# A cross-attention kernel: another order of GpSimd's work, and the last batch's gamma and beta on VectorE

### What does this kernel compute?

```python
q = hidden_state @ Wq + bq
k = encoder_hidden_state @ Wk + bk
v = encoder_hidden_state @ Wv + bv
scores = jnp.einsum('bkgld,bksd->bkgls', q, k) * scale
scores = scores + encoder_attention_mask[:, :, None, :, :]
attn = jax.nn.softmax(scores, axis=-1)
out = jnp.einsum('bkgls,bksd->bkgld', attn, v)
out = out.transpose(0, 3, 1, 2, 4).reshape(b, l, H)
out = out @ Wo + bo
x = out + hidden_state
mu = jnp.mean(x, axis=-1, keepdims=True)
var = jnp.var(x, axis=-1, keepdims=True)
return (x - mu) * jax.lax.rsqrt(var + EPS) * gamma + beta
```

### What was edited?

GpSimd's c1 stands first in beat 0, ahead of attn0. The bias addition to the residual goes from beat 11 to beat 3, and factors (of the layer norm) to the head of beat 8. TensorE's fourth chunk of the first output half, y0.3, goes from beat 13 to beat 15, and y1.0 to y1.2 move up. VectorE's add0 goes from beat 15 to beat 0 of the next step. Gamma and beta of the last batch are applied by VectorE, at the end of its last step.

```diff
@@ PE_WORK
-           ("q3.0", -7), ("q3.1", -7), ("y0.0", 26), ("y0.1", 27), ("y0.2", 27), ("mturn2", 12), ("y0.3", 29), ("y1.0", 29),
-           ("y1.1", 30), ("y1.2", 31), ("y1.3", 31)]
+           ("q3.0", -7), ("q3.1", -7), ("y0.0", 26), ("y0.1", 27), ("y0.2", 27), ("mturn2", 12), ("y1.0", 29), ("y1.1", 29),
+           ("y1.2", 30), ("y0.3", 31), ("y1.3", 31)]
@@ DVE_WORK
-DVE_WORK = [("top3", 16), ("turn1", 17), ("add1", 33), ("scale1", 18), ("back1", 19), ("stats0", 35), ("top0", 4),
+DVE_WORK = [("top3", 16), ("add0", 32), ("turn1", 17), ("add1", 33), ("scale1", 18), ("back1", 19), ("stats0", 35), ("top0", 4),
             ("turn2", 21), ("scale2", 22), ("back2", 23), ("stats1", 39), ("top1", 8), ("turn3", 25),
-            ("scale3", 26), ("back3", 27), ("top2", 12), ("turn0", 13), ("scale0", 14), ("back0", 15), ("add0", 31)]
+            ("scale3", 26), ("back3", 27), ("top2", 12), ("turn0", 13), ("scale0", 14), ("back0", 15)]
@@ POOL_WORK
-POOL_WORK = [("attn0", 16), ("mlow3", 16), ("c1", -16), ("x0", -15), ("x1", -14), ("attn1", 20), ("mlow0", 4), ("k", -12),
-             ("attn2", 24), ("mlow1", 8), ("q0", -8), ("factors", 40), ("q1", -7), ("gamma0", 42), ("q2", -5), ("bias", 27),
-             ("attn3", 28), ("mlow2", 12), ("q3", -4),
-             ("gamma1", 45), ("c0", -17)]
+POOL_WORK = [("c1", -16), ("attn0", 16), ("mlow3", 16), ("x0", -15), ("x1", -14), ("bias", 19), ("attn1", 20), ("mlow0", 4),
+             ("k", -12), ("factors", 40), ("attn2", 24), ("mlow1", 8), ("q0", -8), ("q1", -7), ("gamma0", 42), ("q2", -5),
+             ("attn3", 28), ("mlow2", 12), ("q3", -4), ("gamma1", 45), ("c0", -17)]
@@ GpSimd, task
-                if name in ("gamma0", "gamma1"):
+                if name in ("gamma0", "gamma1") and not (isinstance(b, int) and b == NB - 1):
                     gamma_beta(b, int(name[5]))
@@ VectorE, step
+                if isinstance(t, int) and t == NB:
+
+                    dve.wait_ge(rows_in, 48)
+                    for n in range(LT * (NB - 1) + 1, LT * NB + 1):
+                        lt = (n - 1) % LT
+                        dve.wait_ge(normed_act, n)
+                        nc.vector.tensor_tensor(normed[:, lt, :], normed[:, lt, :], gamma_row[:, :], ALU.mult).then_inc(gamma_done, 1)
+                        dve.wait_ge(gamma_done, n)
+                        nc.vector.tensor_tensor(normed[:, lt, :], normed[:, lt, :], beta_row[:, :], ALU.add).then_inc(out_ready, 1)
```

### What did one profiled run look like?

One profiled execution on the slowest core, in us unless ns is written; L12 is line 12 of the kernel. 1 busy time (PEld: TensorE's weight loads), 2 busy tenths in 40 slices (PEclk: granted clock), 3 DMA queues, 4 the chain that ended last, 5 costly groups with the idle time before them and its releaser, 6 DMA issues.

```text
span 728.1 us, 12082 instructions
## 1 busy us (share of the span) xinstructions
PE 629.1 (86%) x3746; PEld 341.2 (47%) x3746; DVE 492.5 (68%) x687; ACT 421.2 (58%) x679; POOL 345.5 (47%) x429
## 2 busy tenths in 40 slices
PE   2368898989999899989999898989999999987862
PEld 2344454545454545545454554545454545532322
DVE  2536577868767776867767677868767776878721
ACT  4215475666746575666647575756747575655530
POOL 5214334372727355371737355471737355443354
PEclk9659899999999999999999999999999999998965
DMA  8783527172644536162644527271634535170101
GB/s 304 224 242 106 169 68 204 37 185 96 166 135 124 159 96 203 58 175 81 159 140 124 159 87 212 66 182 65 168 131 124 161 100 143 45 197 3 57 4 58
DMA packets 58850, 95.05 MB, mean 131 GB/s; under 512 B 14401, under 2 KB 36929, under 8 KB 58817
## 3 DMA queue, kind: packets, MB, share of 16 engines
q1 hardware_dynamic: 58816, 94.66, 44.5%
HBM read 64.23 MB, written 29.36 MB: 129 GB/s over the span
## 4 chain that ended last, share of the span: by engine, by line
PE 43%; issue 24%; POOL 20%; ACT 4%; DVE 4%; DMA 3%; SPq 1%; POOLq 1%; ACTq 0%; DVEq 0%
PE work_bank L473 14%; PE s_pair L495 13%; PE sum_bank L528 8%; PE work_bank L480 7%; POOL cT_l L395 3%; POOL normed L418 3%; POOL resid L444 3%; POOL attn_l L401 3%; DVE tops L746 2%; POOL q_parts L432 2%; POOL normed L420 2%; ACT normed L687 2%; POOL rstd L409 1%; PE turn_bank L540 1%; ACT probs L645 1%
## 5 line engine op out<-in xcount | busy, mean ns | idle before, releaser
L746 DVE TRANSPOSE_TENSOR_REDUCE tops<-s_pair 128x32 f32<-128x1024 f32 x256 | 319.7, 1249 | 180.7 <-PE s_pair L495 179.2
L645 ACT ACTIVATE probs<-s_pair 128x1024 f32<-128x1024 f32 x256 | 261.7, 1022 | 214.6 <-PE s_pair L495 214.6
L495 PE MATMUL s_pair<-q_stack,k_stack 50*128 50x512 f32 (+1 forms) x1024 | 202.4, 467 | 25.7 <-DVE tops L746 10.9
L401 POOL TENSOR_TENSOR attn_l<-attn,attn_h 128x256 fp32r<-128x256 f32 x64 | 46.8, 731 | 291.8 <-ACT attn_h L675 291.8
L495 PEld LDWEIGHTS s_pair<-q_stack,k_stack 50*128 50x128 f32 (+1 forms) x1024 | 81.7, 193 | 139.6 <-DVE tops L746 73.9
L528 PE MATMUL sum_bank<-probs,v_ones 128*32 128x512 f32 x1024 | 143.4, 633 | 1.1 <-ACT probs L645 1.1
L473 PE MATMUL work_bank<-xT_h,wq_h 128*128 128x256 f32 x256 | 79.4, 310 | 4.7 <-DVE wq_l L817 4.7
L480 PE MATMUL work_bank<-wo_h,attn_h 128*128 128x512 f32 x128 | 60.6, 473 | 15.3 <-POOL attn_l L401 15.3
L473 PE MATMUL work_bank<-xT_h,wq_l 128*128 128x256 f32 x256 | 73.0, 285 | 0.0
L473 PE MATMUL work_bank<-xT_l,wq_h 128*128 128x256 f32 x256 | 73.0, 285 | 0.0
L473 PEld LDWEIGHTS work_bank<-xT_h,wq_h 128*128 128x128 f32 x256 | 49.3, 193 | 27.8 <-issue 27.5
(11 more groups left out here) (72 smaller groups left out, 821.2 us busy)
## 6 DMA issues: line engine op xcount, KB each, us to landing
q_scratch<-q_parts SPq DMA_DIRECT2D x32, 512.0 KB, 3.2
q_stack<-q_scratch SPq DMA_DIRECT2D x64, 256.0 KB, 4.3
c_full<-in_ctx_cols SPq DMA_DIRECT2D x16, 512.0 KB, 4.2
x_full<-in_x_cols SPq DMA_DIRECT2D x16, 512.0 KB, 3.8
q_stack<-q_scratch SPq DMA_DIRECT2D x64, 128.0 KB, 5.1
resid<-in_x SPq DMA_DIRECT2D x16, 512.0 KB, 3.4
out_y<-normed SPq DMA_DIRECT2D x15, 512.0 KB, 5.8
k_scratch<-k_parts SPq DMA_DIRECT2D x16, 256.0 KB, 2.1
```

The lines of the kernel that those rows point to most:

```text
L401: nc.gpsimd.tensor_tensor(low, attn[grp % 2][:, :], high.bitcast(F32), ALU.subtract).then_inc(attn_low, 1)
L495: last = nc.tensor.matmul(dst[:, h, :], k_stack[par][r, grp, st * P:(st + 1) * P], q_stack[par][r, GROUPS * grp + 2 * pair:GROUPS * grp + ...
L645: nc.scalar.activation(probs[:, 2 * (i % 4):2 * (i % 4) + 2, :], s2_pair[:, :, :], ACT.Exp).then_inc(exp_done, 1)
L746: nc.vector.tensor_reduce(tops[:, grp, st, :].rearrange("p (k n) -> p k n", k=2)[:, :, 16 * pair:16 * (pair + 1)], s1_pair[:, :, :].rearra ...
```

### How fast was the old version?

| | |
|---|---|
| time, median of 3 runs | 729.33 us (729.1 to 732.65) |
| the profiled execution: its time, its span | 729.88 us, 728.1 us |
| TensorE busy | 629.1 us, 86% of the span |
| VectorE busy | 492.5 us, 68% |
| ScalarE busy | 421.2 us, 58% |
| GpSimd busy | 345.5 us, 47% |
| chain of waits, by engine | PE 43%, issue 24%, POOL 20%, ACT 4%, DVE 4%, DMA 3% |

### Faster or slower?

New time over old: 0.9079, so faster.

The changed kernel takes 662.32 us (median of 4 runs, 662.02 to 665.36); the kernel before, on the same chip, 729.62 us (4 runs, 729.1 to 732.65). The ratio is 0.9079, with a 95% interval of 0.9043 to 0.9116: 67.3 us less. The profiled execution took 662.51 us, its span is 660.7 us (728.1 before).

What follows compares the result with a forecast made beforehand. TensorE was taken to set the pace, standing still twice a batch for GpSimd. Terms: 23.1 + 11.3 + 12 (clock) + 4.0 (tail wait) + 2.4 (gamma, beta) - 3 (add0) = 50 us, so 679 us, range 669 to 693.

Steps and rivals of the forecast that it cites:

- the clock: TensorE's granted clock falls behind the keys' projection's wait, about 1.5 us each, 8 batches of 13; an estimated 12 us saved.
- the first wait: TensorE waits 1.8 us for ctx's second half in front of the keys' projection; 23.1 us in all, which goes.
- the charge for add0: add0 in beat 0 behind the maxima may make the keys' projection wait 0.1 to 0.2 us, 3 us in all.
- factors: Moving factors ahead spares ScalarE its 1.7 us wait, held to be off the path; no term in the sum.
- the tail: TensorE's 3.96 us wait for the fourth split goes (4.0 us); gamma and beta on VectorE save about 2.4 us.
- both waits of TensorE for GpSimd: Twice a batch, before the keys' projection (23.1 us in all) and before y0.3 (11.3 us); the change removes both.
- gamma and beta on VectorE: At the end, four operations at 0.69 us each instead of 1.26 us on GpSimd; about 2.4 us saved.
- The rival by which the kernel would have been slower: Late add0 makes the keys' projection wait 4.6 us, not 1.8, in 14 batches; near 751 us; slower given 0.03.

### Why was the prediction right in direction and short by 17 us?

The main cause of the measured 67.3 us is one operation's place in GpSimd's queue. The low part of ctx's second half stood behind the split of the attention's first group, which GpSimd couldn't start before ScalarE had delivered; the keys' projection waited 1.7 to 1.8 us for it in every batch, and in 11 of 14 batches TensorE's clock fell behind that wait. With that one entry put first and nothing else changed, the kernel took 687.57 us instead of 728.71: 41.1 us, about six tenths of the whole.

The forecast was 679 us, about 50 us less; the two spans are 67.4 us apart. The 17.4 us between are 4.0 for the clock, 5.4 for the first wait together with the charge for add0, 3.4 for factors, 1.5 in the tail and 3.9 at the start, less 0.8 elsewhere.

- The prediction held that both waits of TensorE for GpSimd would go: that of the keys' projection (k.0) for the low part of ctx's second half (c1), worth 23.1 us, and that of the output projection's fourth chunk (y0.3) for the split of the attention's fourth group, worth 11.3. They went: no wait of TensorE for GpSimd is left in the steady part. The stretches that held them gained 25.5 us without the clock, and 11.2 us. It had counted the first wait from 100 us on, and so in 13 batches where there are 14 (the projection at 81.8 us waited 1.66 us): 1.7 us short.
- It held that the clock falls because of the wait and would stay up without it, worth an estimated 12 us. The mechanism was right: with c1 alone put first the granted clock is 1.00 from 100 to 580 us, against 0.96 over most stretches of 40 us before; with TensorE's other wait for GpSimd cured and this one left, it still fell. The size is the mis-sized term: 16 us. It had taken the mean distance of the batches, 40.5 us, for a mix of batches with and without the loss and so counted 8 of 13; but that mean held the last distance, 35.96 us, which is short because no projection of a later batch is left to do. Counted one by one, the loss is in 11 of 14 batches, at 1.46 us each.
- The step that failed outright, a term put at nothing: factors ahead "spares ScalarE its 1.7 us wait, which isn't on the path". With factors alone moved, the kernel took 714.59 us instead of 728.71, 14.1 us less. ScalarE's wait pushed the next exponentials back, and with them the score matmuls of beat 11, which took 1.07 us instead of 0.74; and the early factors also brought the fourth split forward, so that y0.3 waited 0.3 us instead of 0.8. In the whole change the second effect is taken up by the moves of the bias addition and y0.3, and 3.4 us are left of the first.
- It charged 3 us for add0 in front of the keys' projection. add0 ends at 333.31 us and the projection starts at 333.36, 0.74 us after the score matmuls in front of it (332.62 us by the timeline); with c1 alone put first and add0 in its old place it starts 0.67 us after them. That is 0.07 us in this batch, as in nine others of the 14, 0.16 us in three and nothing in one: about 1 us in all. Its time and place were read rightly; the charge was too high.
- In the tail it had 4.0 us for the wait and 2.4 us for gamma and beta on VectorE. The stretch gained 7.9 us. Gamma and beta gave 2.4 us by the trace, each operation 0.69 us in place of 1.26. The Trainium skill, "Trainium Architecture — The Big Picture", section "The five engines, in one table", calls streaming elementwise work on GpSimd twice as slow as on VectorE; this trace has 1.26 / 0.69 = 1.8. TensorE's wait of 3.96 us went. The last 1.5 us are not accounted for; the tail's clock differs from execution to execution.
- It had nothing for the start, where 3.9 us were gained. Of these, 1.8 us lie ahead of VectorE's first row maximum, which comes at 39.1 to 42.0 us in the six traces without order by what was changed (42.04 with factors alone, 39.11 with all): that is scatter. The other 2.1 us lie in the first sixteen beats. Four of the five changed kernels gained 1.9 to 3.3 us there, the one that has only the bias addition, y0.3 and add0 moved nothing, and the granted clock divides them in the same way: from about 6.3 to 10.8 us behind the first maximum it is 0.50 in that kernel and in the kernel before, and 1.00 in the four. So most of it is the clock, which rose earlier; whether the order of the work made it rise earlier stays open. The same stretch in the kernel before and in the changed one:

```profile
47.20:51.80 4.60, 4.60 (x21) 3.71 (x20) 1.98 (x2) 1.20 (x1) 0.00 (x0) 0.50 1.07 380
```

```profile
45.50:50.10 4.60, 3.42 (x24) 2.33 (x23) 3.19 (x4) 0.79 (x1) 0.00 (x0) 1.00 1.03 363
```


The parts alone make 41.1 + 14.1 + 17.1 = 72.3 us, with gamma and beta 74.7, where the whole gave 67.3. By the traces the overlap is y0.3's wait, which the earlier factors (7.2 us of it in 14 batches) and the moves of the bias addition and y0.3 both take away; each of these times is itself uncertain by some us.

The rival by which the kernel would have been slower, a projection that waits 4.6 us for a late add0, needed VectorE to be far behind; in beat 0 add0 ended 0.05 us before the projection started.

### What carries over to other kernels?

Where an engine works through its list in order, the first question about a wait is not how busy the releasing engine is, but what stands in front of the operation in its queue: GpSimd was busy 47% of the time and still stopped TensorE twice a batch, once because an operation whose input was ready stood behind one whose input wasn't, and once because it stood behind a long addition that nothing waited for yet. Price a wait of TensorE with the slower clock behind it, and count such events one by one, not from a mean that also holds filling and draining. A short wait of an engine that is not the bottleneck is off the path only if the work behind it in its own queue has slack too.

### What did the runs show of the hardware?

- TensorE's clock fell behind a standstill of 1.8 us in the middle of a stretch in which it was otherwise busy nearly all the time (37.4 of 40 us): granted clock 0.54 over the 3.7 us behind it, twelve matmuls in 2.92 us instead of 1.68. It did so in 11 of 14 batches and not in the other three, with standstills of 1.7 to 1.8 us in both. With only the 0.8 us standstill left, the granted clock was 1.00 over the whole stretch from 100 to 580 us, and all the distances between batches up to 590 us were within 37.7 to 37.9 us.
- With the bias addition moved and only the 1.8 us standstill left, the first twelve distances between batches went from 38.5 to 41.8 us, most of them near 38.8 or 40.3 and one 41.8, as if none, one or two such losses of 1.5 us fell into a batch; three of 40.7 to 40.9 us do not fit. The wait was 1.7 to 1.8 us in all of them.
